# Alternating attention banks, split score products, and two sets of FFN tiles behind attention

**Profile.** The page is one execution under the profiler, slowest core; times in us unless marked ns, Lnnn a source line. Parts: engine busy times, 40 slices in busy tenths (PEclk is TensorE's granted clock), DMA queues, the critical chain, the costliest instruction groups (busy, mean ns, idle before and its releaser), DMA issues.

```text
span 1957.9 us, 35025 instructions; the slowest of 8 cores (1940.6 to 1957.9 us)
## 1 busy us (share of the span) xinstructions
PE 1606.0 (82%) x12306; PEld 599.9 (31%) x12346; DVE 1028.3 (53%) x1429; ACT 1347.6 (69%) x1420; POOL 221.4 (11%) x186
## 2 busy tenths in 40 slices
PE   4578878658878887988989888988897998967787
PEld 1233334112222222333323233333332333323443
DVE  4245534268999655455345535445555455266542
ACT  2334355769989878877797877878877878852432
POOL 2233342111211000000000000000000000000000
PEclk9788989889989999999999989999998999989898
DMA  9666655886777411111141111113311111020000
GB/s 212 199 165 191 214 182 173 261 271 220 240 268 222 176 67 47 47 58 57 47 144 47 57 47 57 47 58 109 127 47 57 47 58 58 1 98 4 19 11 22
DMA packets 70070, 216.86 MB, mean 111 GB/s; under 512 B 6480, under 2 KB 33232, under 8 KB 59216
## 3 DMA queue, kind: packets, MB, share of 16 engines
q1 hardware_dynamic: 47792, 141.11, 21.4%
q0 software_dynamic: 22112, 73.51, 12.8%
HBM read 191.63 MB, written 31.46 MB: 114 GB/s over the span
## 4 chain that ended last, share of the span: by engine, by line
PE 47%; DVE 14%; DMA 9%; ACT 8%; SPq 7%; DVEq 6%; issue 6%; POOL 1%; ACTq 1%; another core or an unknown queue 0%; POOLq 0%
PE PS L849 12%; PE PS L883 9%; PE PS L786 8%; PE PS L769 8%; ACT Et L974 7%; SPq L275 4%; PE PS L796 3%; DVEq L1038 2%; DMA w1a<-w1T 2%; PE PS L820 2%; DMA h<-w2T 2%; PE PS L546 2%; DVE wgt L1039 2%; DVE hm L1108 2%; DVE q2s L1104 2%
## 5 line engine op out<-in xcount | busy, mean ns | idle before, releaser
L974 ACT ACTIVATE Et<-PS,negG 128x1024 bf16<-128x1024 f32 x1024 | 1064.4, 1134 | 232.7 <-PE PS L772 201.2
L769 PE MATMUL PS<-Qp,Kp 64*128 64x512 bf16 x1024 | 364.4, 387 | 135.2 <-ACT Et L974 117.0
L772 PE MATMUL PS<-Qp,Kp 64*128 64x512 bf16 x1024 | 372.0, 394 | 0.0
L786 PE MATMUL PS<-Et,Vp 128*32 128x512 bf16 x4096 | 324.9, 401 | 28.9 <-DVEq L1002 27.2
L849 PE MATMUL PS<-w1q,q1f 128*128 128x512 fp8e4 x1024 | 254.6, 387 | 28.1 <-DVE q1f L1154 28.1
L1160 DVE SCALAR_TENSOR_TENSOR h<-PS,c1o,b1b 128x512 f32<-128x512 f32 x128 | 95.7, 748 | 292.0 <-PE PS L849 291.1
L883 PE MATMUL PS<-w2q,q2f 128*128 128x512 fp8e4 x1024 | 240.8, 384 | 1.9 <-ACT q2f L989 1.6
L769 PEld LDWEIGHTS PS<-Qp,Kp 64*128 64x128 bf16 x1024 | 90.3, 93 | 444.6 <-issue 433.7
L796 PE MATMUL PS<-Et,ones_b 128*32 128x512 bf16 x2048 | 202.4, 396 | 0.0
L546 PE MATMUL PS<-wv_b,zT 128*128 128x512 bf16 x498 | 126.6, 396 | 33.1 <-ACT vst L455 18.4
L849 PEld LDWEIGHTS PS<-w1q,q1f 128*128 128x128 bf16 x1024 | 88.4, 99 | 179.0 <-issue 98.1
(11 more groups left out here) (126 smaller groups left out, 1552.9 us busy)
## 6 DMA issues: line engine op xcount, KB each, us to landing
Kp<-kscr SPq DMA_DIRECT2D x32, 1024.0 KB, 4.8
h<-w2T POOLq DMA_DIRECT2D x64, 512.0 KB, 5.3
Vp<-vscr SPq DMA_DIRECT2D x32, 1024.0 KB, 5.5
xs<-x_tm SPq DMA_DIRECT2D x32, 512.0 KB, 10.4
w1a<-w1T SPq DMA_DIRECT2D x16, 1024.0 KB, 14.8
h<-w1T POOLq DMA_DIRECT2D x32, 512.0 KB, 5.4
kscr<-kcs SPq DMA_DIRECT2D x64, 128.0 KB
vscr<-vst SPq DMA_DIRECT2D x64, 128.0 KB, 2.8
```

The costliest lines, as they stand in the source:

```text
L769: e.matmul(Sp[it % 2][:, 0:512], K[0:64, j * 128:(j + 1) * 128], Q[0:64, :], start=True, stop=True, tile_position=(0, 0), skip_group_check ...
L772: e.matmul(Sp[it % 2][:, 512:1024], K[64:128, j * 128:(j + 1) * 128], Q[64:128, :], start=True, stop=True, tile_position=(64, 0), skip_gro ...
L786: e.matmul(cV[32 * r:32 * r + 32, :], Vp[b % 2][:, j, 32 * r:32 * r + 32], E[:, 512 * (r // 2):512 * (r // 2) + 512], start=(j == 0), stop ...
L974: e.activation(Et[it % NE][:], Sp[it % 2], AF.Exp, bias=negG[:, m:m + 1], scale=SCALE).then_inc(SM["aEX"], 1)
```

**Starting point.**

- time, median of 3 runs: 1965.3 us (1960.11 to 2081.88)
- profiled execution: its time, its span: 1959.47 us, 1957.9 us
- first exponential, last exponential: 352.5 us, 1742.1 us
- 450 to 650 us (first block): TensorE busy, granted clock: 160.63 us of 200, 0.95
- 665 to 1744 us (blocks 2 to 4): TensorE busy, granted clock: 961.70 us of 1079, 0.97
- 1744 to 1958 us (behind attention): TensorE busy, granted clock: 162.30 us of 214, 0.89
- 550 to 650 us: ScalarE busy, VectorE busy: 94.15 us, 91.79 us
- 900 to 1100 us: ScalarE busy, VectorE busy: 162.14 us, 101.28 us

**Reference program.**

```python
# x: (4, 4096, 1024) float32, 16 heads of 64
z = layernorm(x)
q, k, v = z @ Wq.T, z @ Wk.T, z @ Wv.T            # per head
q, k = q*cos - roll(q, 1)*sin, k*cos - roll(k, 1)*sin
attn = softmax(q @ k.T / sqrt(64))                # 4096 keys
x = x + (attn @ v) @ Wo.T
# feed-forward, 1024 -> 4096 -> 1024, ternary weights, 8-bit activations
def bitlinear(x, w, b):
    xq = act_quant(rmsnorm(x))       # 127 / max|x| of each row, rounded
    wq = weight_quant(w)             # mean|w| of the tensor, rounded to -1, 0, 1
    return xq @ wq.T + b
h = gelu(bitlinear(layernorm(x), w1, b1))
x = x + bitlinear(h, w2, b2)
```

**Change tried.**

- Only in the first block the attention banks alternate between pairs: odd pairs write banks 6 and 7, which the side operations use only later. There the values of a step are never put off.
- The two scores of a step no longer stand together: one comes ahead of values, sums and the burst, one between these and the other side operations.
- The plan runs on over block borders, at 4.6 operations a step in place of 5.2, plus 3.6 in step 1 of a pair and minus 3.6 in step 2. A transpose counts 0.4 in place of 0.6. The layer norm of a block's first tile has a chain of its own.
- Behind attention odd tiles get a second h (in the K buffers) and a second q2f (in a V buffer), and four quantized rows in place of two (in Et). TensorE's order there is FFN 1 of tile t, transposes of t+1, second transposes of t-1, FFN 2 of t-1. VectorE does the statistics and quantization of tile t ahead of the output of FFN 2 of tile t-1, and the first output half of FFN 2 of the third block's last tile moves behind FFN 1 of the tail's first tile.

```diff
-RATE = 5.2
-TR_COST = 0.6
+RATE = 4.6
+SHIFT = 3.6
+TR_COST = 0.4
 WO_STEP = 5
 BURST = 26
+NSTEP = NQB * STEPS
...
+    def share(self, step):
+
+        return RATE + {1: SHIFT, 2: -SHIFT}.get(step % (NKT // 2), 0.0)
 
...
-                if self.credit <= 0:
+                while self.credit <= 0:
                     self.step += 1
-                    self.credit += RATE
-                self.ops[self.qb][self.step] += 1
+                    self.credit += self.share(self.step)
+                if self.step >= NSTEP:
+                    return
+                self.ops[self.step] += 1
                 self.credit -= cost
-            self.slot_step[(kind, t, i)] = self.qb * STEPS + self.step
+            self.slot_step[(kind, t, i)] = self.step
 
     def not_before(self, step):
         if self.step < step:
-            self.step, self.credit = step, RATE
+            self.step, self.credit = step, self.share(step)
+
...
     def one_block(self, fb):
-        self.qb, self.step, self.credit, self.free = fb + 1, WO_STEP, RATE, 0
+        self.not_before((fb + 1) * STEPS + WO_STEP)
         t0 = 4 * fb
         for t in range(t0, t0 + 4):
             for hf in range(2):
                 self.new_slot("wo", t, hf, 8, 1.0)
-        self.ln[fb] = self.step + 3
-        if fb:
-            self.new_slot("f2", t0 - 1, 0, 32, 1.0)
-        self.not_before(self.ln[fb] + 2)
+            if t == t0:
+                self.ln[(fb, 0)] = self.step + 2
+        self.ln[(fb, 1)] = self.step + 3
         for t in range(t0, t0 + 4):
-            self.new_slot("t1", t, 0, 8, TR_COST)
+            if fb < NQB - 1 or t == t0:
+                self.new_slot("t1", t, 0, 8, TR_COST)
             for fc in range(8):
                 self.new_slot("f1", t, fc, 8, 1.0)
             g = self.step + 1
             self.gelu[t], self.rms[t] = g, g + 6
+            if fb == NQB - 1:
+                if t + 1 < NTT:
+                    self.new_slot("t1", t + 1, 0, 8, TR_COST)
+                if t > t0:
+                    self.turn(t - 1)
+                self.rows_out(t - 1)
+                continue
             self.not_before(g)
             if t:
                 self.free = BURST
-                for hf in range(2) if t > t0 else (1,):
-                    self.new_slot("f2", t - 1, hf, 32, 1.0)
+                self.rows_out(t - 1)
             self.not_before(g + 8)
-            for k in range(4):
-                self.new_slot("t2", t, k, 8, TR_COST)
-        assert self.qb == NQB or self.step < STEPS - 1, self.step
+            self.turn(t)
+        assert fb == NQB - 1 or self.step < (fb + 2) * STEPS, self.step
...
-        cV = bank(4)
-        cD = bank(5)
+
+        def cV(b):
+            return bank(6 if b < NP and b % 2 else 4)
+
+        def cD(b):
+            return bank(7 if b < NP and b % 2 else 5)
...
+        hk = [Kp[i].ap().bitcast(F32) for i in range(2)]
+        qe = [Et[i].ap().bitcast(F16) for i in (4, 5)]
+
+        def spare(t):
+            return t in TAIL and t % 2 == 1
+
+        def hs(t, lo, n):
+
+            if spare(t):
+                return hk[lo // 2048][:, lo % 2048:lo % 2048 + n]
+            return h[:, lo:lo + n]
+
+        def q2row(t, q):
+            if t in TAIL and q >= 2:
+                return qe[q - 2]
+            return q2s[q % 2][:]
+
+        def q2t(t):
+            return Vp[0] if spare(t) else q2f
...
-                    if b >= 1:
-                        e.wait_ge(SM["vEV"], b)
+                    if b >= 2:
+                        e.wait_ge(SM["vEV"], b - 1 if b <= NP else b)
+                    if b == 4:
+                        e.wait_ge(SM["vW2s"], 2)
...
+                    if fb == NQB - 1:
+                        break
+                    for t in range(4 * fb, 4 * fb + 4):
+                        yield from turn1(t)
+                        yield from ffn1(t)
                         if t:
-                            yield from ffn2(t - 1, 1)
-                        for q in range(4):
-                            k = SLOT[("t2", t, q)]
-                            e.wait_ge(SM["vQ2"], 4 * t + q + 1)
-                            wait_slot(k)
-                            for c in range(8):
-                                mm = e.transpose(
-                                    xbank(k).bitcast(F16)
-                                    [:, c * 128:(c + 1) * 128],
-                                    q2s[q % 2][:, c * 128:(c + 1) * 128],
-                                    eye_h[:])
-                                if c == 7:
-                                    mm.then_inc(SM["pX"], 1)
-                                yield
+                            for hf in range(2):
+                                yield from ffn2(t - 1, hf)
+                        yield from turn2(t)
+                yield from turn1(TAIL[0])
+                for t in TAIL:
+                    yield from ffn1(t)
+                    if t + 1 < NTT:
+                        yield from turn1(t + 1)
+                    if t > TAIL[0]:
+                        yield from turn2(t - 1)
+                    for hf in range(2):
+                        yield from ffn2(t - 1, hf)
+                yield from turn2(NTT - 1)
                 for hf in range(2):
                     yield from ffn2(NTT - 1, hf)
+
...
             units = side()
-            for p in range(NIT // 2):
+            score(0)
+            for p in range(NSTEP):
                 s = p % (NKT // 2)
-                qb, ls = divmod(p, STEPS)
-                if s == 2 and p >= 2:
-                    its = range(2 * p - 4, 2 * p)
-                elif s == 1 or p == 0:
+                score(2 * p + 1)
+                if p < STEPS:
+                    its = range(2 * p - 2, 2 * p) if p else range(0)
+                elif s == 1:
                     its = range(0)
                 else:
-                    its = range(2 * p - 2, 2 * p)
-                if qb == 0:
-                    if p == 0:
-                        score(0)
-                    score(2 * p + 1)
-                    for it in its:
-                        values(it)
+                    its = range(2 * p - 4 if s == 2 else 2 * p - 2, 2 * p)
+                for it in its:
+                    values(it)
+                for it in its[::2]:
+                    sums(it)
+                for _ in range(PLAN.burst[p]):
+                    next(units)
+                if 2 * p + 2 < NIT:
                     score(2 * p + 2)
-                    if ls == STEPS - 1:
-                        score(2 * p + 3)
-                    for it in its[::2]:
-                        sums(it)
-                    if ls == 48:
-                        e.wait_ge(SM["vW2s"], 1)
-                        e.matmul(bank(6)[:, 0:1], ones_f[:], w2s1[:],
-                                 start=True, stop=True, skip_group_check=True
-                                 ).then_inc(SM["pW2s"], 1)
-                else:
-                    if p > STEPS:
-                        score(2 * p)
-                        score(2 * p + 1)
-                    for it in its:
-                        values(it)
-                    for it in its[::2]:
-                        sums(it)
-                    for _ in range(PLAN.burst[qb][ls] + PLAN.ops[qb][ls]):
-                        next(units)
+                for _ in range(PLAN.ops[p]):
+                    next(units)
+                if p == 58:
+                    e.wait_ge(SM["vW2s"], 1)
+                    e.wait_ge(SM["vEV"], 3)
+                    e.matmul(bank(4)[:, 0:1], ones_f[:], w2s1[:], start=True,
+                             stop=True, skip_group_check=True
+                             ).then_inc(SM["pW2s"], 1)
...
-                e.activation(r2[:], lnmv[:, :, 1], AF.Ln, scale=1.0 + EPS,
+            def ln_chain(fb, part):
+                w = slice(1, 4) if part else slice(0, 1)
+                e.wait_ge(SM["vLN"], 2 * fb + part + 1)
...
                     k = SLOT[("t2", t, q)]
                     e.wait_ge(SM["pX"], k + 1)
-                    e.activation(q2f[:, 8 * q:8 * q + 8, :],
+                    if q == 0:
+                        e.wait_ge(SM["pX"], SLOT[("f2", t - 2, 1)] + 1)
+                    e.activation(q2t(t)[:, 8 * q:8 * q + 8, :],
                                  xbank(k).bitcast(F16).rearrange(
                                      "p (c q) -> p c q", q=128),
                                  AF.Identity, bias=nrnd[:]
...
-                e.tensor_scalar(q2s[q % 2][:], h[:, q * 1024:(q + 1) * 1024],
+                if t in TAIL and q == 0:
+                    e.wait_ge(SM["pX"], SLOT[("t2", t - 1, 3)] + 1)
+                e.tensor_scalar(q2row(t, q), hs(t, q * 1024, 1024),
                                 s2c[:, 0:1], RND, ALU.mult, ALU.add
                                 ).then_inc(SM["vQ2"], 1)
 
...
-                        if g == 64:
-                            w2_scale()
```

(124 more changed lines are left out.)

107 lines of the change are left out of this document (40 added, 67 removed).

**Estimate beforehand.** In blocks 2 to 4 TensorE was taken to set the pace, its idle time of about 117 us capping the gain. Terms 50 + 20 + 18 = 88 us off 1965 gave 1877, taken as 1880 us, range 1845 to 1922.

**Effect.** The kernel now needs 1.6% more time.

The changed kernel takes 1992.9 us (median of 4 runs, 1991.24 to 1996.25) against 1960.1 us (median of 3) for the kernel before in the same comparison: a ratio of 1.0165, 95% interval 1.0134 to 1.0195. The change makes it slower by 1.65%. In some executions the cores of one die run at a lower clock for part of the time; medians and ratios here leave these out.

The account below looks back on a forecast made before the run.

Parts of the forecast that it names:

- the term for blocks 2 to 4: Blocks 2 to 4: shift 15 us, lower rate 15 us and split scores 20 us, together a gain of 50 us.
- A lower rate leaves fewer bare steps: Blocks 2 to 4: same products spread over more steps, some 6 fewer bare ones a block at 0.9 us, 15 us gained.
- The shift of 3.6 operations inside a pair: Blocks 2 to 4: fills step 1 and empties step 2, about 0.6 us in each of 24 pairs, 15 us gained.
- Split scores: Blocks 2 to 4: keep one score ahead of ScalarE during bursts and products, 20 us gained.
- Alternating banks in the first block: First block: remove ScalarE's 30.5 us of waits for the ring; counted as 20 us, VectorE being 92% busy.
- Two sets of tiles behind attention: Behind attention: a tile falls from 38.6 to about 33 us, 18 us gained over three tiles.
- The way to the other side that the forecast named: Each split score waits for the exponential just begun: 0.3 us in 384 steps, 115 us, leaving about 1990 us.

**Why the prediction was wrong.**

The forecast was 1880 us, faster by 4%; the kernel became slower by 1.65% (ratio 1.0165). The forecast added three gains: 50 us in blocks 2 to 4 (a lower rate, a shift of operations inside a head pair, split scores), 20 us in the first block (alternating banks) and 18 us behind attention (second tiles). On core 0 blocks 2 to 4 together became 38 us longer, the first block 7 us (10 in the mean of the eight cores), and the stretch behind attention 10 us shorter. The step that failed first is the term for blocks 2 to 4: its lower rate and split scores had the wrong sign, and the new order of the side operations at the head of each block, with which they meet, was put at nothing. The term for the first block had the wrong sign too.

That order is: FFN 1 of a block's first tile stands directly behind the output projection, with a layer norm chain of its own. Before, one chain served four tiles, the plan let some steps pass, and from the third block on half of FFN 2 of the tile before stood in between. The main cause of the loss is this new order together with the new numbers of the plan. Four kernels, all with split scores, show it (the first of them keeps the first block and the tail of before, which lie outside these blocks). The entries are the length of a block in us, mean of blocks 3 and 4, on core 0 and, in brackets, over the eight cores:

| | old numbers (5.2 operations a step, transposes 0.6, no shift) | new numbers (transposes 0.4, shift 3.6) |
|---|---|---|
| old order | 375.6 (374.2) | 368.8 (370.1), at 4.7 operations a step, since 4.6 does not fit |
| new order | 373.0 (372.9) | 381.6 (381.5), at 4.6: the changed kernel |

The new order costs 11 to 13 us a block with the new numbers and nothing with the old ones (it wins 1 to 3); the new numbers win 4 to 7 us with the old order and lose 9 with the new one. Of the whole kernel's ratio of 1.0165, putting the old order back leaves 1.0054, putting the old numbers back 1.0080. The rest is about what alternating banks cost alone, 10 to 13 us. Which part of the order does it (the chain of its own, the steps that no longer pass, FFN 2) was not separated.

The timeline of the changed kernel, core 0, in the fourth block shows what the order does. L906 is the transposes of q1s, L1070 the division of the attention block, L994 the layer norm's function on ScalarE, L1216 VectorE's evacuation of q1f, L919 FFN 1, L816 a score and L1029 an exponential:

```profile
1446.82 0.23 PE L906 MATMUL PS<-eye_h,q1s 128*128 128x128 f16 x1
...
1448.63 0.56 PE L906 MATMUL PS<-eye_h,q1s 128*128 128x128 f16 x7
...
1452.31 3.36 DVE L1070 RECIPROCAL Dn<-Dn 128x256 f32<-128x256 f32 x2
1452.32 0.30 ACT L994 ACTIVATE r<-lnmv,eps2v 128x3 f32<-128x3 f32 x1 [3.15 <-DVEq L1213]
...
1455.59 0.63 DVE L1216 TENSOR_SCALAR q1f<-PS 128x1024 bf16<-128x1024 f16 x1
...
1456.48 1.01 PE L919 MATMUL PS<-w1q,q1f 128*128 128x512 fp8e4 x2 [7.28 <-DVE q1f L1216]
1457.42 0.60 PE L816 MATMUL PS<-Qp,Kp 64*128 64x512 bf16 x1
...
1458.19 1.11 ACT L1029 ACTIVATE Et<-PS,negG 128x1024 bf16<-128x1024 f32 x1 [4.25 <-PE PS L819]
```

The transposes are done by 1449.2, but VectorE takes q1f out only at 1455.59: statistics of the last output tile and two reciprocals stand ahead of it in its program. TensorE, whose instructions come in order too, waits 7.28 us with FFN 1 at its head; ScalarE first waits 3.15 us for VectorE and then 4.25 us for a score behind that FFN 1. The next score runs 0.60 us instead of 0.39. The stretch around it, in the view that the next rows also come from (the stretch, its length, then busy time and instructions of TensorE, its weight load, VectorE, ScalarE and GpSimd, the granted clock, DMA), has a granted clock of 0.50, the lower level of 1.2 GHz:

```profile
1453.00:1459.00 6.00, 2.52 (x16) 0.54 (x16) 5.29 (x14) 1.75 (x2) 0.00 (x0) 0.50 0.00 0
```

Over the first two pairs of the fourth block, the same view gives, for the changed kernel:

```profile
1395.69:1489.86 94.17, 78.50 (x638) 24.74 (x641) 46.26 (x78) 70.19 (x69) 2.36 (x1) 0.93 0.18 63
```

and for the changed kernel with the old order and 4.7 operations a step:

```profile
1371.61:1456.20 84.59, 76.75 (x651) 25.47 (x655) 43.48 (x67) 71.29 (x69) 2.35 (x1) 1.00 0.28 102
```

That is 9.6 of the 14.0 us between the two kernels in this block (7.4 of 11.5 in the second block, but only 4.7 of 11.5 in the third), with fewer TensorE instructions and a mean granted clock of 0.93 in the longer one, so that a part of it ran at the lower level, against 1.00 in the other. TensorE's wait for q1f in the stretch is 7.3 us with the new order, and 1.1 with the old one, where in this block the 32 products of FFN 2 run while VectorE works.

This wait alone does not make the loss, for with the old numbers it is there too. The rows below are the third block of each of the four kernels, core 0, each followed by TensorE's waits for q1f (sum, times, longest): old order and old numbers, new order and old numbers, old order and new numbers, new order and new numbers.

```profile
990.39:1366.65 376.26, 339.76 (x2781) 115.92 (x2784) 186.77 (x263) 301.38 (x283) 14.04 (x12) 0.96 0.18 65
PE PS L849 <- DVE q1f L1154: 8.6, 4, 4.1
...
997.67:1370.62 372.95, 335.09 (x2781) 115.80 (x2784) 187.55 (x273) 302.32 (x285) 13.84 (x12) 0.97 0.19 66
PE PS L919 <- DVE q1f L1216: 10.3, 4, 6.5
...
1001.73:1371.61 369.88, 335.41 (x2781) 114.54 (x2784) 185.01 (x262) 302.96 (x283) 13.96 (x12) 0.97 0.17 59
PE PS L927 <- DVE q1f L1230: 4.2, 4, 1.1
...
1014.31:1395.69 381.38, 339.65 (x2781) 115.00 (x2784) 189.20 (x272) 304.95 (x285) 13.99 (x12) 0.96 0.18 63
PE PS L919 <- DVE q1f L1216: 10.4, 4, 7.3
```

With the old numbers the old order waited for q1f too, 4.1 us at the second tile, and the new order trades that for 6.5 us at the first: 8.6 us become 10.3. With the new numbers the old order had only short waits left to lose, and 4.2 us become 10.4. That is 6 of the 11.5 us in this block. TensorE's busy time, for the same instructions, makes 4 more (335.41 to 339.65), under a mean granted clock of 0.96 against 0.97; with the old numbers it falls by 5 (339.76 to 335.09) while the clock rises from 0.96 to 0.97. Why the mean clock differs between these kernels was not tested, and stays open.

Two steps below rest on these rows of the kernel before, core 0: VectorE's waits in the first block, and TensorE behind attention.

```profile
DVE w2sum L1023 <- DMA h<-w2T: 19.1, 12, 5.5
...
DVE Dn L1000 <- PE PS L796: 10.8, 2, 7.3
```

```profile
1768.66 7.07 PE L883 MATMUL PS<-w2q,q2f 128*128 128x512 fp8e4 x32
...
1784.41 15.66 PE L849 MATMUL PS<-w1q,q1f 128*128 128x512 fp8e4 x64 [1.05 <-DVE q1f L1154]
...
1897.49 13.97 PE L849 MATMUL PS<-w1q,q1f 128*128 128x512 fp8e4 x64 [1.05 <-DVE q1f L1154]
```

Step by step:

- **A lower rate leaves fewer bare steps, 15 us.** Wrong in sign. With dense transposes in both, going from 5.2 to 4.7 operations a step made blocks 3 and 4 longer by 6 us each (361.0 and 360.5 to 366.9). TensorE's waits for q1f rose from none to 5.7 us in the third block; that these are the whole price was not shown by a run of its own.
- **The shift of 3.6 operations inside a pair, 15 us.** It was to fill the step of a pair that has no values. Two steps around it took 5.74 us in place of 5.4, which gives 0.34 us a pair where the forecast took 0.6. Measured, it is worth nothing: blocks 3 and 4 took 375.5 and 376.7 us with it and 375.4 and 375.2 without, scores together in both. ScalarE's wait of 1.61 us behind put-off values did shrink, to 0.62, but TensorE's work was only moved.
- **Split scores, 20 us gain.** A loss. Alone they cost 0.31% (0.11 to 0.51), 6 us, and put together again in the changed kernel they give back 5 to 6 us in each of blocks 3 and 4. A lone score makes TensorE change once more between products of 64 rows, of 32 columns and of the whole array in each step. With products in two halves around the sums, which adds two such changes and moves no score, blocks 3 and 4 became 17 us longer each (core 5); two products that need 0.44 us then stood for 0.54. The Trainium skill, page TensorEngine Tiling (Array Packing), section Key Properties, states that changing the tiling mode drains TensorE; the trace fits this, with 0.10 us lost at a change. Part of the price came back: with the split alone TensorE's busy time in the third block rose from 330.1 to 339.8 us (at a granted clock of 0.98 and 0.96), and its waits for exponentials there fell from 22.6 us to 17.5.
- **Alternating banks in the first block, 20 us.** Worth less than nothing: alone they made that block 6 us longer on core 0 (297.6 against 291.7), 11 us in the mean of the eight cores (300.5 against 289.8), and the kernel 10 to 13 us slower (1974 and 1977 us against 1964). The forecast said that the banks remove ScalarE's waits of 30.5 us. Half stayed (16.3 us), because the change also makes TensorE wait 14.4 us for VectorE's scale of w2. And what sets the block's end is VectorE, which makes the FFN weights there. Its wait of 10.8 us for TensorE went, but all its waits for loads of w1 and w2 together rose from 20.5 us to 39.3 (39.0 with the banks alone). TensorE's gain came back as one wait of 22 us for the output projection's weights, which are loaded only behind VectorE's last chunk. That VectorE was 92% busy stood in the forecast; it should have taken the whole gain. Why the loads came later is open.
- **Two sets of tiles behind attention, 18 us.** The mechanism was right: a tile fell from 38.6 to 33.2 us, 33 forecast, and the three tiles from the first FFN 1 to the last, which took 113.1 us before, took 98.9. Of these 14 us 10 were left. The forecast said that the FFN 2 half which moved behind the first FFN 1 adds no products there. It adds 32, 7.07 us, taken from a time in which TensorE had to wait anyway: the wait ahead of the first FFN 1 grew to 16.14 us, and that stretch, with less to do, took 41.5 us in place of 40.2. From the last FFN 1 to the end it took 63.2 us in place of 60.4.
- **Transposes counted at 0.4 had no price in the forecast.** They are the best part of the change: alone they make the kernel 1944.4 us, ratio 0.9889 (0.9866 to 0.9913), and blocks 3 and 4 shorter by 8 us each.
- **The way to the other side that the forecast named**, 0.3 us of waiting for the exponential at each split score, was not the way it came. TensorE's waits for exponentials in the third block fell, from 22.6 us to 14.7.

In blocks 3 and 4 (mean of the two) the runs make a chain from 368.4 us before: dense transposes 360.8, with the lower rate 366.9, with split scores and shift as well 368.8, and with the new order 381.6. Three of these steps cancel, and on this path the last one is the loss. By another path, 368.4 to 375.6 with the scores split, 373.0 with the new order, 381.6 with the new numbers, the last step is the numbers: it is their meeting that costs.

**What to carry to other kernels.**

Work that stands between a product and the chain it feeds on is often there to cover the chain; before moving it, look at what the engine at the chain's end, here VectorE, has in its program at that time, because an in-order engine that waits 7 us, as TensorE did here, holds up everything behind it. Products in a stretch where an engine must wait anyway cost nothing; behind attention, 7 us of them were moved out of such a stretch and had to be paid. And when a change turns several things at once, run them one by one and then in pairs: one number of this plan alone made the kernel 1.1% faster, inside a change that made it 1.65% slower, and an order that cost nothing with the old numbers cost 11 to 13 us a block with the new ones.

**What the runs showed of the hardware.**

TensorE lost 0.10 us when it went from products of one tile form to those of another (0.54 us for two products of 0.218 us each between values and sums). At some hundred steps a block that makes, as an estimate, 10 us a block for one more change in each step; with two more changes blocks 3 and 4 grew by 17 us each. After the wait of 7.28 us TensorE's next score took 0.60 us in place of 0.39, at a granted clock of 0.50 (1453 to 1459 us), and the granted clock over the first two pairs of that block was 0.93, against 1.00 in the kernel with the old order, which waits 1.1 us there.
